# Layer 2's position rows and probability band: three of four transfers of a head as one run of 896 floats a partition

## The edit

The DRAM buffers are laid out by partition, then tile, then column, with 256 floats a tile (before: by tile, then partition, 384 floats a tile for the position rows). The store of the rows takes, for each partition, 896 floats in one run: four tiles of 128 results with three blocks of constants between them, which now lie in `by_place` itself. The skewed read takes 896 floats a partition in one transfer (before: two transfers), and the band's read takes 896 floats a partition, of which the turns use 4 x 128. The band's store is still two transfers of 192 floats a tile. The constants come from a host array, `L2_between`; layer 0 stores the last block of each slot and the corners of the band's buffer, and layer 2 loads the blocks of `by_place`. `xn`, `xnT` and `place_rest` share the memory of `band`.

```diff
@@ layer 0, SyncE
-                sp.wait_ge(*q4_set.at(7))
+                sp.dma_start(between[:, :], w["L2_between"]).then_inc(between_read, 16)
+                sp.wait_ge(*q4_set.at(5))
...
                 for slot in range(kept.SLOTS):
-                    for n, at in enumerate((0, 2 * P)):
-                        one = beside[:, n * P:(n + 1) * P].unsqueeze(1).to_broadcast([P, NT, P])
-                        sp.dma_start(kept.rows(slot)[:, :, at:at + P], one).then_inc(cleared, 16)
+                    sp.dma_start(kept.rows(slot)[:, NT - 1, P:2 * P], between[:, :]).then_inc(cleared, 16)
+                    for rows, cols in ((slice(0, P // 2), slice(kept.W - P // 2, kept.W)), (slice(P // 2, P), slice(0, P // 2))):
+                        sp.dma_start(kept.straight(kept.band_dram, slot)[rows, :, cols], between[rows, 0:P // 2].unsqueeze(1).to_broadcast([P // 2, NT, P // 2])).then_inc(cleared, 16)
@@ layer 2, tiles
-        xn, xnT = m.sb("xn", [P, NT, D]), m.sb("xnT", [P, S])
...
-        by_place = m.sb("by_place", [P, 2, NT, R])
-        band, bandT = m.sb("band", [P, 3, NT, R]), m.sb("bandT", [P, 2, S])
+        by_place = m.sb("by_place", [P, 2, NT, 2 * R])
+        band, bandT = m.sb("band", [P, 3, (NT - 1) * W + R]), m.sb("bandT", [P, 2, S])
+        place_rest = band[0:HD, 2, 0:R]
+        xn, xnT = band[:, 0, 0:NT * D].rearrange("p (t d) -> p t d", t=NT), band[:, 1, 0:S]
@@ layer 2, skewed views
-            return bass.AP(whole.tensor, whole.offset + 1, [[W + 1, P], [P * W, NT], [1, R]])
+            return bass.AP(whole.tensor, whole.offset + 1, [[NT * W + 1, P], [1, (NT - 1) * W + R]])
...
+        def by_distance(h):
+            whole = kept.rows(h)
+            return bass.AP(whole.tensor, whole.offset + P - 1, [[kept.PITCH - 1, P], [1, NT * W - P]])
@@ layer 2, SyncE
+                for n in range(2):
+                    sp.dma_start(by_place[:, n, 0:NT - 1, R:2 * R], w["L2_between"].unsqueeze(1).to_broadcast([P, NT - 1, P])).then_inc(between_read, 16)
...
+                sp.wait_ge(between_read, 16 * 2)
...
-                    sp.dma_start(kept.rows(k)[:, :, P:2 * P], by_place[:, k % 2, :, :]).then_inc(rel_sent[k % SLOTS].sem, 16)
+                    sp.dma_start(kept.rows(k).rearrange("p t c -> p (t c)")[:, 0:NT * 2 * P - P], by_place[:, k % 2, :, :].rearrange("p t r -> p (t r)")[:, 0:NT * 2 * R - R]).then_inc(rel_sent[k % SLOTS].sem, 16)
...
-                    if h < 3:
-                        for tiles in (slice(0, NT // 2), slice(NT // 2, NT)):
-                            sp.dma_start(rel[:, h % 3, tiles, :], by_distance(h, tiles=tiles)).then_inc(rel_read[h % SLOTS].sem, 16)
-                    else:
-                        for rows, cols in windows():
-                            sp.dma_start(rel[rows, h % 3, :, cols], by_distance(h, rows=rows, cols=cols)).then_inc(rel_read[h % SLOTS].sem, 16)
+                    read = rel[:, h % 3, :, :].rearrange("p t c -> p (t c)")[:, P:]
+                    sp.dma_start(read, by_distance(h)).then_inc(rel_read[h % SLOTS].sem, 16)
...
-                    sp.dma_start(band[:, h % 3, :, :], skewed(band_dram, h)).then_inc(band_read[h % SLOTS].sem, 16)
+                    sp.dma_start(band[:, h % 3, :], skewed(band_dram, h)).then_inc(band_read[h % SLOTS].sem, 16)
@@ DRAM layout
-        self.PITCH = 3 * P
+        self.PITCH = NT * 2 * P
...
-        return dram[slot % self.SLOTS, :].rearrange("(t p c) -> p t c", t=NT, c=self.W)
+        return dram[slot % self.SLOTS, :].rearrange("(p t c) -> p t c", t=NT, c=self.W)
```

More of the change, by code:

```diff
@@ L251, in layers_0_and_1 @@
         wnat1, wnat2 = m.sb("wnat1", [P, 2 * HID4P + HID4]), m.sb("wnat2", [P, 2 * HID4P + HID4])
-        beside = m.sb("beside", [P, 2 * P])
+        between = m.sb("between", [P, P])
         wg1, wu1, wd1 = ffn_views(hT[0])
@@ L291, in layers_0_and_1 @@
         mix_bank = lambda k: (pP[:, 1, :], pF[:, :])[k % 2]
-        weights1_read, ffn1_read, ffn2_read, rows_read, cleared = [m.sem(n) for n in ("weights1_read", "ffn1_read", "ffn2_read", "rows_read", "cleared")]
+        weights1_read, ffn1_read, ffn2_read, rows_read, between_read, cleared = [m.sem(n) for n in ("weights1_read", "ffn1_read", "ffn2_read", "rows_read", "between_read", "cleared")]
         ups_read, wdn_read = m.sem("ups_read"), m.sem("wdn_read")
@@ L357, in _ @@
                     sp.dma_start(dst, src).then_inc(weights1_read, 16)
-                sp.wait_ge(*q4_set.at(7))
+                sp.dma_start(between[:, :], w["L2_between"]).then_inc(between_read, 16)
+                sp.wait_ge(*q4_set.at(5))
                 for dst, src in ups_weights:
                     sp.dma_start(dst, src).then_inc(ups_read, 16)
+                sp.wait_ge(between_read, 16)
                 for slot in range(kept.SLOTS):
-                    for n, at in enumerate((0, 2 * P)):
-                        one = beside[:, n * P:(n + 1) * P].unsqueeze(1).to_broadcast([P, NT, P])
-                        sp.dma_start(kept.rows(slot)[:, :, at:at + P], one).then_inc(cleared, 16)
+                    sp.dma_start(kept.rows(slot)[:, NT - 1, P:2 * P], between[:, :]).then_inc(cleared, 16)
+                    for rows, cols in ((slice(0, P // 2), slice(kept.W - P // 2, kept.W)), (slice(P // 2, P), slice(0, P // 2))):
+                        sp.dma_start(kept.straight(kept.band_dram, slot)[rows, :, cols], between[rows, 0:P // 2].unsqueeze(1).to_broadcast([P // 2, NT, P // 2])).then_inc(cleared, 16)
                 for s in range(B):
@@ L378, in _ @@
                     sp.dma_start(dst, src).then_inc(wdn_read, 16)
-                sp.wait_ge(cleared, 16 * 2 * kept.SLOTS)
+                sp.wait_ge(cleared, 16 * 3 * kept.SLOTS)
             @block.gpsimd
@@ L387, in _ @@
                 pool.memset(q4.half_step[:, :], 0x1FFFFF).then_inc(q4_set.sem, 1)
-                pool.memset(beside[:, 0:P], 0.0).then_inc(q4_set.sem, 1)
                 for up in (upq[:, :, :, :], upk[:, :, :, :], upv[:, :, :]):
                     pool.memset(up, 0.0).then_inc(q4_set.sem, 1)
-                pool.memset(beside[:, P:2 * P], BIG).then_inc(q4_set.sem, 1)
                 def roots(i):
@@ L1355, in layer2 @@
         last_k, minus_last = m.sb("last_k", [P, 1]), m.sb("minus_last", [P, 1])
-        place_k, place_last, place_rest = m.sb("place_k", [HD, R]), m.sb("place_last", [HD, 1]), m.sb("place_rest", [HD, R])
+        place_k, place_last = m.sb("place_k", [HD, R]), m.sb("place_last", [HD, 1])
         place_p = [m.sb(f"place_p{j}", [HD, R], BF16) for j in range(3)]
@@ L1407, in skewed @@
             whole = straight(dram, h)
-            return bass.AP(whole.tensor, whole.offset + 1, [[W + 1, P], [P * W, NT], [1, R]])
[L1410 to L1414, removed]
+            return bass.AP(whole.tensor, whole.offset + 1, [[NT * W + 1, P], [1, (NT - 1) * W + R]])
+        def by_distance(h):
+            whole = kept.rows(h)
+            return bass.AP(whole.tensor, whole.offset + P - 1, [[kept.PITCH - 1, P], [1, NT * W - P]])
         loaded, first_loaded, places_loaded, pool_set, dve_set = [m.sem(n) for n in ("loaded", "first_loaded", "places_loaded", "pool_set", "dve_set")]
-        spread, wide_spread = m.sem("spread"), m.sem("wide_spread")
+        spread, wide_spread, between_read = m.sem("spread"), m.sem("wide_spread"), m.sem("between_read")
         q_first, k_first = m.ev("q_first"), m.ev("k_first")
@@ L1422, in layer2 @@
         by_slot = lambda n, of=1: [Event(m, f"{n}{slot}", 16 * of) for slot in range(SLOTS)]
-        rel_sent, rel_read = by_slot("rel_sent"), by_slot("rel_read", WINDOWS)
+        rel_sent, rel_read = by_slot("rel_sent"), by_slot("rel_read")
         band_sent, band_read = by_slot("band_sent", WINDOWS), by_slot("band_read")
@@ L1735, in keep_places @@
                         act.wait_ge(*of_head(rel_sent, h - 2))
-                    act.copy(by_place[:, h % 2, :, :], pA[:, :].rearrange("p (t r) -> p t r", t=NT)).then_inc(places_kept.sem, 1)
+                    act.copy(by_place[:, h % 2, :, 0:R], pA[:, :].rearrange("p (t r) -> p t r", t=NT)).then_inc(places_kept.sem, 1)
                 k_made = (k_first.at(1), k_split.at(1), k_split.at(2))
@@ L1899, in turn_band @@
                     for t in range(NT):
-                        last = pe.transpose(pT[:, bank_of["band", h], t * P:(t + 1) * P], band[:, h % 3, t, :], ident[:, :])
+                        last = pe.transpose(pT[:, bank_of["band", h], t * P:(t + 1) * P], band[:, h % 3, t * W:t * W + R], ident[:, :])
                     last.then_inc(bandT_ready.sem, 1)
@@ L2467, in host_arrays @@
     out["identb"] = np.eye(P).astype(mybir.dt.np(BF16))
+    out["L2_between"] = (BIG * (np.arange(P)[::-1][None, :] > np.arange(P)[:, None])).astype(np.float32)
     out["maskb"] = (BIG * (np.arange(P)[None, :] > np.arange(P)[:, None])).astype(mybir.dt.np(BF16))
@@ L2563, in __init__ @@
         self.SLOTS, self.W = 4, 2 * P
-        self.PITCH = 3 * P
```

(7 more changed lines are left out.)

## The computation

```python
idx = jnp.arange(T)
rel = jnp.tril(idx[:, None] - idx[None, :])
rk = embk[rel]
rv = embv[rel]
scale = 1.0 / np.sqrt(d).astype(np.float32)
att = jnp.einsum('bhtd,bhsd->bhts', q, k) * scale + jnp.einsum('bhtd,tsd->bhts', q, rk)
causal = idx[None, :] <= idx[:, None]
att = jnp.where(causal[None, None], att, -jnp.inf)
att = jax.nn.softmax(att, axis=-1)
y = jnp.einsum('bhts,bhsd->bhtd', att, v) + jnp.einsum('bhts,tsd->bhtd', att, rv)
```

## The kernel as it stood

| | us |
|---|---|
| median of 3 runs | 483.32 (482.72 to 485.51) |
| profiled execution, its own time | 482.02 |
| span of its slowest core (core 6) | 480.2 |
| PE / DVE / ACT busy in the span | 421.8 / 320.7 / 264.1 |
| layer 2's loop over items: first and last use of `rel` | 263.8, 339.0 |
| DMA, whole span | 66905 packets, 49.54 MB |

### Its profile

The page is one execution under the profiler, slowest core; times in us unless marked ns, Lnnn a source line. Parts: engine busy times, 40 slices in busy tenths (PEclk is TensorE's granted clock), DMA queues, the critical chain, the costliest instruction groups (busy, mean ns, idle before and its releaser), DMA issues. The chain is left out here.

```text
span 480.2 us, 8555 instructions; the slowest of 8 cores (472.3 to 480.2 us)
## 1 busy us (share of the span) xinstructions
PE 421.8 (88%) x2933; PEld 303.6 (63%) x2958; DVE 320.7 (67%) x806; ACT 264.1 (55%) x665; POOL 75.0 (16%) x146
## 2 busy tenths in 40 slices
PE   3899999999999978989787877878969999999984
PEld 2466756766779557988555655656735667777543
DVE  1589898999874746588693879797344567672116
ACT  3455767776666465566223867878523422115870
POOL 2114334235213102131261100000010000000000
PEclk9999999999999989899878889999987999999997
DMA  5976000000000090000068999999698560000000
GB/s 120 274 160 176 23 22 3 22 24 3 21 23 22 25 289 17 3 0 1 23 187 209 248 262 247 280 249 258 162 257 252 140 91 1 1 1 6 1 0 23
DMA packets 66905, 49.54 MB, mean 103 GB/s; under 512 B 7271, under 2 KB 62619, under 8 KB 66715
## 3 DMA queue, kind: packets, MB, share of 16 engines
q1 hardware_dynamic: 65294, 46.62, 37.0%
q0 software_dynamic: 704, 1.59, 1.3%
q10 hardware_dynamic: 864, 0.79, 0.6%
HBM read 30.81 MB, written 18.09 MB: 102 GB/s over the span
## 5 line engine op out<-in xcount | busy, mean ns | idle before, releaser
L2280 ACT ACTIVATE d_hid<-d_pX 128x512 f32<-128x512 f32 x32 | 18.9, 599 | 44.9 <-PE d_pX L2351 44.9
L1767 ACT ACTIVATE c_prob<-c_pS,c_low 128x128 f32<-128x128 f32 (+1 forms) x64 | 34.9, 545 | 15.6 <-DVE c_low L1669 15.3
L1882 PE MATMUL c_pT<-c_ident,c_prob 128*128 128x128 f32 x160 | 30.0, 287 | 7.9 <-ACT c_probT L1774 4.4
L2351 PE MATMUL d_pX<-d_xnT,wup 128*128 128x512 f32 x64 | 32.1, 614 | 0.3 <-ACT d_hid L2280 0.3
L2362 PE MATMUL d_pX<-d_wdown,d_hid 128*128 128x128 f32 x224 | 30.3, 284 | 0.0
L2362 PEld LDWEIGHTS d_pX<-d_wdown,d_hid 128*128 128x128 f32 x224 | 27.6, 196 | 1.9 <-issue 1.0
L1026 PE MATMUL a_pG<-a_projected,a_wg 128*128 128x512 f32 x48 | 25.6, 614 | 3.4 <-DVE a_act_in L532 3.4
L2299 ACT ACTIVATE d_probT<-d_pX 128x512 f32<-128x512 f32 (+1 forms) x48 | 20.9, 565 | 8.4 <-PE d_pX L2395 5.0
L757 ACT ACTIVATE a_prob<-a_pS,a_low 128x128 f32<-128x128 f32 (+3 forms) x32 | 16.9, 528 | 15.4 <-DVE a_low L544 15.4
L1033 PE MATMUL a_pU<-a_projected,a_wu 128*128 128x512 f32 x48 | 24.8, 599 | 0.1
L2201 DVE TENSOR_REDUCE d_low<-d_pY 128x1 f32<-128x256 f32 (+3 forms) x42 | 19.5, 485 | 7.6 <-PE d_pY L2339 7.5
(11 more groups left out here) (452 smaller groups left out, 1132.1 us busy)
## 6 DMA issues: line engine op xcount, KB each, us to landing
band_dram<-c_prob SPq DMA_DIRECT2D x32, 192.0 KB, 5.0
c_rel<-rel_dram SPq DMA_DIRECT2D x26, 192.0 KB, 4.8
rel_dram<-c_by_place SPq DMA_DIRECT2D x16, 256.0 KB, 5.2
c_band<-band_dram SPq DMA_DIRECT2D x16, 256.0 KB, 5.1
x_all<-x SPq DMA_DIRECT2D x8, 256.0 KB, 5.7
rel_dram<-a_beside SPq DMA_DIRECT2D x8, 256.0 KB, 3.7
ln_rows<-a_ln SPq DMA_DIRECT2D x8, 256.0 KB, 2.3
wup<-L_upT SPq DMA_DIRECT2D x8, 256.0 KB, 5.7
```

What stands on the lines that cost most here:

```text
L1767: act.activation(prob[:, h % 3, at_prob(n):at_prob(n) + k_of(n)], pS[:, n % SB, 0:k_of(n)], ACT.Exp, bias=low[:, n:n + 1], scale=-1.0, acc ...
L1882: last = pe.transpose(pT[:, bank_of["item", n], u * P:(u + 1) * P], prob[:, n // NT % 3, at_prob(n) + u * P:at_prob(n) + (u + 1) * P], ide ...
L2280: act.activation(hid[:, e % 2, c, :], up_bank(n), ACT.Gelu).then_inc(hid_made.sem, 1)
L2351: pe.matmul(up_bank(n), wup[:, e, c * P:(c + 1) * P], xnT[:, :], start=True, stop=True).then_inc(up_ready.sem, 1)
```

## Timing with the edit

New time over old: 1.0227, so slower.

The changed kernel takes 494.1 us (median of 4, 492.59 to 496.43) against 484.41 us for the kernel before on the same occasions (482.72 to 487.51): a ratio of 1.0227, 95% interval 1.0178 to 1.0276, so 8.6 to 13.4 us slower. The profiled execution took 496.43 us; its slowest core is core 5 (span 494.6 us). The rows of before stand for core 6, and core 6 is shown here where not said otherwise (span 480.2 us before, 488.4 after).

The account below looks back on a forecast made before the run. In layer 2's loop no engine was full and the DMA engines just kept pace (share 0.99). Added bytes cost 8.5 us over 16 heads, about half reaching the end: 483.3 + 4.2 = 487.5 us, range 479 to 496.

Parts of the forecast that it names:

- the added bytes outweigh the packets saved: Layer 2's loop: packets a head fall from 2048 to 896, but 1280 KB become 1728 KB, costing 0.5 us a head more.
- The rate of the long runs: Layer 2's three 448 KB transfers a head: at about 340 GB/s, as for 4 KB weight runs, they take 4.05 us.
- the 0.53 us forecast: Layer 2's load a head: from 5.0 us to 5.55 us, given as 0.5 us more, 8.5 us over 16 heads.
- only about half of the added load would reach the end: Layer 2's loop: about half of 8.5 us shows, because reads run heads ahead and the loop's start gains.
- the forecast 4.2 us: Whole kernel: the part of layer 2's added 8.5 us expected in the time, 483.3 + 4.2 = 487.5 us.
- The 4.0 us that the prediction read: Layer 2's loop: VectorE waits only 4.0 us for the skewed rows, so transfers seldom hold an engine up.
- the loop would start earlier thanks to fewer packets: Start of layer 2's loop: gains from fewer packets in first store and read, against 384 KB of constants; no size given.
- The way to the other side: Layer 2: 896-float runs at 400 GB/s, 4.9 us a head, 4.0 us wait vanishes, 479.3 us; faster by over 0.5%: 0.27.

## Review

### Why the direction was right and the size too small

The main cause: the DMA engines were already full in layer 2's loop (share 0.99 at 261 GB/s), and the long runs carry constants and gaps, 1728 KB a head in place of 1280. The loop took 88.3 us in place of 75.3 (cores 4 to 7). With the store and the band's read put back to short runs, and only the skewed read left long (1344 KB a head), the kernel took 1.0028 times the time before (0.9974 to 1.0081), against 1.0227 with all three long. And the kernel before, given a read of 256 KB a head that nothing uses, slowed by 13.6 us on dies where every core's granted clock was 0.94 or more (489.3 us against 475.7), with its loop about as long as the changed kernel's (87.7 us).

1. That the added bytes outweigh the packets saved: right. A head's packets fell from 2048 to 896, and the loop grew. On core 6 the time of a packet follows a straight line in its length over six kernels, 7.8 ns a packet and 49 ns for 1000 bytes. By it 1152 packets fewer give back 0.56 us a head on 16 engines (1152 x 7.8 ns / 16), and 448 KB more (458,752 bytes) cost 1.41 us. The net is 0.85 us, 13.6 us over 16 heads (an estimate); the loop of that core grew by 11.0. With the band's read alone short again, 57% of the added bytes left, the loop kept 69% of its growth over all 8 cores.

2. The rate of the long runs, taken as 340 GB/s from weight loads in 4 KB runs elsewhere in the trace: too high. The whole mix of the changed loop moved 282 to 302 GB/s over the 8 cores (299 on core 6), and core 6's line puts packets of 3584 bytes at 185 ns each, 311 GB/s. So a head's load grew by 0.85 us (estimate from the traces) and not by the 0.53 us forecast. The fast stretch of 4 us was a poor base for a mix that runs for 85 us. The Trainium skill's "HBM Reference" (Specifications (TRN2)) gives about 358 GB/s a core with both cores of a pair busy; the 282 to 302 measured lie below it.

3. That only about half of the added load would reach the end, since reads run heads ahead: this step failed as well. On core 6 the loop grew by 11.0 of the 13.6 us, four fifths. Together with the rate it made the forecast 4.2 us where 8.6 to 13.4 were measured; the two count about alike (0.85 for 0.53 us a head, four fifths for a half). The lead was there, but it didn't keep up: by the line the engines need 5.9 us a head where they needed 5.05, for every head again, and VectorE came to wait for the skewed rows 12 times in 16 heads in place of 3. On core 6 it waited 19.2 us for them in place of 4.0, SyncE 15.1 us in place of 0.2 for a head's store to land, and the band store, with nothing added to it, landed after 7.4 us in place of 5.0. The 4.0 us that the prediction read are the least of the 8 cores, whose mean was 7.3 before and 21.7 after.

4. That the loop would start earlier thanks to fewer packets: not seen. Over the 8 cores the first use of the skewed rows moved from 262.6 to 263.6 us.

5. The way to the other side, 896-float runs at 400 GB/s and so a shorter loop: not seen, and no run shows that rate; over 60 us of the changed loop the whole mix moved 302 GB/s on the fastest core, and landings grew longer.

What stays open: with only the skewed read long, the loop is 77.6 us against 75.3 before, so some 2 us may belong to that read's form or to its 64 KB more; the pitch of 4096 bytes may be worth some 2 us of the loop (85.9 us over the 8 cores when the rows lie 4288 bytes apart, 87.6 at 4096) that the time didn't show (ratios 1.0231 and 1.0227). Whether the 16 engines or the memory behind them set the rates wasn't tried.

### What to carry to other kernels

Before merging short runs into long ones by carrying padding along, weigh both sides in the engines' time. Here a packet was worth about 110 bytes (means of all 8 cores) to 160 bytes (core 6, 7.8 ns against 0.0493 ns a byte), so by this estimate a merge pays only if it carries less filler than that for each packet saved. The three here carried 398 on average (458,752 bytes for 1152 packets): the store and the band's read 512, the skewed read, with which alone the time stayed within 1% of what it was, 171. Where the DMA share is near 1, few waits on transfers are no sign of slack: here most of the added load came out in the time, and transfers to which nothing was added landed later too. Merging that adds no bytes wasn't tried here; it is the case to try.

### What the runs showed of the hardware

A read from GpSimd's queue that no other engine waits for delayed SyncE's transfers: with it, the skewed read landed after 7.1 us in the median on core 6, and before after 4.9 us. The Trainium skill says in "DMA: Bandwidth & Descriptors" (Issuing engines are not separate DMA queues) that transfers started by ScalarE, SyncE or GpSimd run on the same 16 DMA engines and interleave; the trace agrees (7.1 us against 4.9).

The cost of a packet in the loop of core 6 was almost a straight line in its length over six kernels, from 634 to 1839 bytes on average, within 2.5%, though the mix of stores and reads differed; with the means of all 8 cores it was one within 3%.
